# A routed-expert and delta-rule layer on one core: returned rows added two beats sooner, and tagged marks stored token by token

### What does this kernel compute?

```python
xn = layernorm(x)
# attention branch
static = xn @ W.T
k = rmsnorm(xn by heads) * k_norm_w            # q = k
per token: S = lam * S; err = v - k^T S; S = S + beta * k (x) err; o = k^T S     # v = -static
attn = layernorm(static + o) * o_norm_w + o_norm_b
# experts
p = softmax(xn @ router_w.T); the two best experts of each token, weights normed to 1
moe = sum_e relu(xn @ w_fc[e].T)^2 @ w_proj[e].T * weight[token, e]
moe = moe + relu(xn @ shared_fc.T)^2 @ shared_proj.T
out = x + attn + moe
```

### What was edited?

It has two parts. The table `FINISH` starts at beat `SLOTS_END + 2` instead of `+ 4`: the eight groups are added in beats 77 to 84 instead of 79 to 86. And the tile `tagged` is laid out with the pair outermost: the 142 marks of one pair (a token of each partition) lie one behind the other, where before neighbouring marks were eight elements (16 bytes) apart. TensorE's moving operand is contiguous with it. VectorE still computes in the old order, and its two results go out with a stride of 142 elements (284 bytes). The row marks, which TensorE loads as weights, stay as they are.

```diff
-FINISH = {j: n for n, j in enumerate(range(SLOTS_END + 4, len(PLAN))) if n < NF}
+FINISH = {j: n for n, j in enumerate(range(SLOTS_END + 2, len(PLAN))) if n < NF}
...
-        tagged = [marks(2 * SLOTS, OHC) for n in range(2)]
+        tagged = [marks(OHC, 2 * SLOTS) for n in range(2)]
...
-                v.tensor_tensor(tagged[u][:, 0:SLOTS, :], slot_mark[u], per_pair(tag, SLOTS), ALU.mult).then_inc(marked, 1)
-                v.tensor_scalar(tagged[u][:, SLOTS:2 * SLOTS, :], slot_mark[u], lane[:, :], None, ALU.mult).then_inc(marked, 1)
+                v.tensor_tensor(tagged[u][:, :, 0:SLOTS].rearrange("p c s -> p s c"), slot_mark[u], per_pair(tag, SLOTS),
+                                ALU.mult).then_inc(marked, 1)
+                v.tensor_scalar(tagged[u][:, :, SLOTS:2 * SLOTS].rearrange("p c s -> p s c"), slot_mark[u], lane[:, :], None,
+                                ALU.mult).then_inc(marked, 1)
...
-                    ins = mm(psname, row_mark[n % 2][:, :, j], tagged[n % 2][:, :, j],
+                    ins = mm(psname, row_mark[n % 2][:, :, j], tagged[n % 2][:, j, :],
                              start=(n == 0 and j == 0), stop=(n == OHN - 1 and j == OHC - 1))
```

### Where does the old version spend its time?

The page is one execution under the profiler, slowest core; times in us unless marked ns, Lnnn a source line. Parts: engine busy times, 40 slices in busy tenths (PEclk is TensorE's granted clock), DMA queues, the critical chain, the costliest instruction groups (busy, mean ns, idle before and its releaser), DMA issues.

```text
span 452.1 us, 10040 instructions
## 1 busy us (share of the span) xinstructions
PE 378.2 (84%) x3172; PEld 284.0 (63%) x3172; DVE 354.2 (78%) x731; ACT 315.8 (70%) x842; POOL 186.6 (41%) x200
## 2 busy tenths in 40 slices
PE   0479989998999889998888899988898888787980
PEld 0347877786988566665556666656666566565770
DVE  5869884698899978899779889979888972333796
ACT  2777856363768478778667878767788778878660
POOL 5075000050648665555555654545656453220000
PEclk9999989998999899999999999999999999999895
DMA  8510020061334333233322332332333243109315
GB/s 226 165 47 1 1 70 2 0 217 35 100 100 129 94 95 106 84 98 101 95 77 80 102 106 81 102 102 77 100 99 99 85 115 93 42 21 289 95 42 133
DMA packets 37826, 41.89 MB, mean 93 GB/s; under 512 B 5168, under 2 KB 26032, under 8 KB 37648
## 3 DMA queue, kind: packets, MB, share of 16 engines
q1 hardware_dynamic: 28752, 29.83, 22.7%
q0 software_dynamic: 4544, 9.32, 7.1%
q10 hardware_dynamic: 4480, 2.10, 1.8%
HBM read 32.38 MB, written 8.85 MB: 91 GB/s over the span
## 4 chain that ended last, share of the span: by engine, by line
PE 49%; DVE 23%; ACT 16%; issue 9%; DMA 1%; ACTq 0%; DVEq 0%
PE ps L1334 14%; PE ps L1432 8%; PE ps L1370 6%; ACT xn L782 5%; DVE tmp L1131 4%; PE ps L1357 4%; DVE xs L1230 4%; PE ps L1420 4%; DVE tmp L1150 4%; PE ps L1489 3%; PE ps L1475 2%; ACT sh L690 2%; DVE xn L1049 2%; PE ps L1320 2%; DVE R L1172 2%
## 5 line engine op out<-in xcount | busy, mean ns | idle before, releaser
L606 POOL DMA_INDIRECT slot_y<-slot_sb,dest_of x71 | 84.8, 1194 | 122.9 <-ACT slot_sb L845 118.2
L684 ACT ACTIVATE sh<-ps 128x512 f32<-128x512 f32 x103 | 61.4, 596 | 84.7 <-PE ps L1334 84.6
L600 POOL DMA_INDIRECT slot_sb<-table,row_of x71 | 78.2, 1102 | 71.3 <-DVE row_of L1104 47.6
L1334 PE MATMUL ps<-slot_sb,wst 128*128 128x128 f32 x568 | 80.0, 285 | 8.8 <-issue 4.4
L1172 DVE TENSOR_TENSOR R<-ps,same 128x512 f32<-128x512 f32 x64 | 43.9, 687 | 53.7 <-PE ps L1489 53.6
L1334 PEld LDWEIGHTS ps<-slot_sb,wst 128*128 128x128 f32 x568 | 70.2, 193 | 19.5 <-issue 14.0
L1131 DVE TENSOR_TENSOR tmp<-ps,GY 128x1024 f32<-128x1024 f32 (+3 forms) x88 | 74.8, 876 | 8.9 <-PE ps L1432 8.2
L1370 PE MATMUL ps<-pj_sb,sh 128*128 x568 | 76.6, 279 | 0.0
L1370 PEld LDWEIGHTS ps<-pj_sb,sh 128*128 128x128 f32 x568 | 72.6, 199 | 0.6 <-issue 0.6
L782 ACT COPY xn<-ps 32x128 f32<-32x128 f32 x256 | 65.4, 255 | 4.8 <-PE ps L1475 2.6
L1150 DVE SCALAR_TENSOR_TENSOR tmp<-tmp,powr 128x1792 f32<-128x1792 f32 (+13 forms) x56 | 67.9, 1213 | 0.3
(11 more groups left out here) (170 smaller groups left out, 474.9 us busy)
## 6 DMA issues: line engine op xcount, KB each, us to landing
wst<-fcT SPq DMA_DIRECT2D x71, 256.0 KB
table<-xn SPq DMA_DIRECT2D x4, 512.0 KB, 3.2
pj_sb<-pjT SPq DMA_DIRECT2D x1, 2048.0 KB, 8.9
KT<-slot_y SPq DMA_DIRECT2D x8, 256.0 KB, 4.5
tmp<-slot_y SPq DMA_DIRECT2D x8, 256.0 KB, 5.2
slot_sb<-table,row_of POOLq DMA_INDIRECT x71, 3.2
slot_y<-slot_sb,dest_of POOLq DMA_INDIRECT x71, 2.3
xs<-x SPq DMA_DIRECT2D x8, 128.0 KB, 4.4
```

The lines of the kernel that those rows point to most:

```text
L600: g.indirect_dma_start(out=xg[t % XG], out_offset=None, in_=table, in_offset=bass.IndirectOffsetOnAxis(ap=row_of[:, t:t + 1], axis=0)).the ...
L606: g.indirect_dma_start(out=slot_y, out_offset=bass.IndirectOffsetOnAxis(ap=dest_of[:, t:t + 1], axis=0), in_=ys[t % NY], in_offset=None).t ...
L684: a.activation(hr[n % 2], psH[n % 2], ACT.Relu).then_inc(h_relu, 1)
L1334: ins = mm(psH[n % 2][:, f * P:f * P + P], w[:, f * P:f * P + P], of, start=True, stop=True)
```

### How fast was the old version?

| what | measured |
|---|---|
| TensorE matmul, share of the span | 378.2 us, 84% |
| VectorE, share of the span | 354.2 us, 78% |
| ScalarE, share of the span | 315.8 us, 70% |
| from 50 to 108 us: VectorE's slot marks times tag (L1022), 8 of 568 elements | 3.6 us, 449 ns each |
| the same: slot marks times lane (L1023), 8 of 568 elements | 2.9 us, 364 ns each |
| the same: row marks (L1020), 8 of 1024 elements | 5.5 us, 686 ns each |
| the same: a float32 product of 4096 elements (L1032) | 4.4 us |
| the same, chain of waits: eight passes of a shared expert's layer (L1334, float32) | 0.89 us |
| rows coming back into KT (L510), from issue to landing | 4.5 us, median of 8 |

### What was predicted before the run?

TensorE's finds were taken to bound 58 to 92 us, then VectorE as slack ran out, and VectorE the tail from 422 us: 452.5 - 3.5 - 4.6 = 444.4 us. It predicted 444.5 us, range 439.5 to 449.5.

### What happened to the run time?

The edit cost 4.8% of the run time.

The changed kernel takes 474.94 us, the median of 4 runs (473.5 to 476.03), against 453.48 us before (median of 4 runs; three of them gave the 452.5 us above). The ratio is 1.0475, with a 95% interval of 1.0418 to 1.0531. The profiled execution took 473.98 us, its span is 472.2 us, and the mean granted TensorE clock is 0.948.

A forecast was written before the change was run, and what follows sets the result against it.

The forecast's parts named there:

- the price of the strided writes: VectorE's two products, 58 to 92 us: from 0.45 and 0.36 to about 0.65 us each, 4 us more in all.
- the range of 10 us: Whole kernel: forecast time of 444.5 us, between 439.5 and 449.5 us.
- The rival that it named: Strided writes three times as dear, last find 5 us later, state delayed, end 458 us; slower by over 1%: 0.04.
- A chance of 0.04 for slower: Whole kernel slower by over 1%: 0.04, against 0.86 for faster by over 1% and 0.10 for within 1%.
- the finds: TensorE, 58 to 92 us: contiguous marks cut a find from 2.05 to about 1.2 us, giving back 6.8 us.
- VectorE as the bound: 58 to 92 us: sooner finds use up VectorE's slack; last marks at about 86 us, some 3.5 of 6.8 us left.
- the tail: VectorE from 422 to 448.54 us: two finishes of 2.31 us move into room in beats 77 and 78, saving 4.6 us.

### Why was the prediction wrong?

**The main cause.** Eight times, VectorE multiplies a batch of 568 zeros and ones (71 for each of eight pairs) by the tag and by the lane, and a find, eight matmuls on TensorE, reads the two products. The change makes VectorE write its two products across the pairs, each 2-byte mark 284 bytes from the last one. Such a product of 568 marks takes 2.58 us (by tag) and 2.79 us (by lane), before 0.45 and 0.36. The product by lane, added to the unchanged kernel and written into free scratch in that pattern, took 2.68 us, and 0.36 us side by side. With the new layout alone the kernel took 4.9% more (ratio 1.0487, interval 1.0441 to 1.0533). With the whole change, but the products written pair by pair, so that only the reads have a stride (of 16 bytes), it took 450.35 us against 454.05 us before, less than before (ratio 0.9924, 0.9898 to 0.9949). So the layout costs nothing by itself; the order in which VectorE writes it is the loss.

**How the loss reaches the end.** From one operation of the chain to the next, the eight batches cost VectorE 34.1 us more (17.2 for the tag products, 16.9 for the lane products). Before, it waited 6.8 us for finds within the stretch, and it was done 5.2 us before the last find ended, of which 0.8 are left. So 34.1 - 6.8 - 4.4 = 22.9 us should reach the last find. It ends 23.2 us later (114.03 us, before 90.85), of which 1.3 us came before the stretch, as the first batch began at 57.60 us instead of 56.27; the account is within about a microsecond of the rest. Why it began later isn't known; with the layout alone it began at 56.57 us. Names, fetches and the expert weights hang on that find, and VectorE's operation on the recurrent state in beat 77, the first beat into which the change puts an addition, is later by 23.0 us.

**The step that failed: the price of the strided writes.** The prediction took the two products at about 0.65 us each, the rate of a contiguous float32 product, 4 us more in all, because it saw in the stride only the loss of a fast rate. They were 2.58 and 2.79 us, 34 us more in all on the chain. No row before the change had a strided 2-byte write, so the term had no measured ground, and the range of 10 us was far too narrow for it. The rival that it named (a write three times as dear, put at 1.3 us more a batch, though three times the 0.81 us of the two products would add 1.6) pointed the right way but was too small as well: the products became six and eight times as dear, and the chain grew by 34.1 / 8 = 4.3 us a batch. A chance of 0.04 for slower was not earned by any row.

The Trainium skill, in "Vector Engine (DVE) Microarchitecture Reference", section 5.2, has a row of its own for 32-bit results, measured on a two-source operation: an output alone that steps 24 words each element runs at 2.50 ns an element, against 1.05 contiguous. The runs here agree in kind: float32 at 71 words took 1.23 us for 568, 2.2 ns each, though at steps of 8 and 16 words it took only 1.4 ns. For 2-byte results at the same 284 bytes the measured price was twice that of float32, 4.7 ns.

**The step that was right in kind and wrong in size: the finds.** Contiguous marks were to bring a find from 2.05 to 1.2 us, held there by the weight loads at 139 ns each. With the marks written pair by pair, at a granted clock of 1.00 from 89 to 90 us, the last find took 0.51 us, 64 ns from one matmul to the next: the weight loads, whose records are 144 ns long, overlap (eight in 0.64 us) and didn't bound it at 139 ns. In the changed kernel seven of the eight finds came behind a wait for VectorE. Four, the last one among them, took 0.73 to 0.74 us at a granted clock of 1.00, and four took 1.15 to 1.17 us at 0.50 to 0.53. The stride of 16 bytes had cost TensorE a factor of four. The Trainium skill says of SBUF ("SBUF — State Buffer", the box on cachelines under the DMA port swizzle) that accesses within a 16-byte line run at the full rate and each crossing into another line is penalised, eight bfloat16 to the line; here 257 ns with a line for each column, 64 ns without, agrees. The weights, whose marks lay 16 bytes apart too, don't show it to that degree: their loads of 128 columns came 80 ns apart.

**The step that fell with it: VectorE as the bound.** That the sooner finds would turn VectorE's slack into the bound was foreseen, with the last marks at 86 us. The forecast's own numbers don't give that: VectorE's last marks came at 85.7 us before, and 4 us more work against 6.8 us of waits puts them at 82.9. With the real prices VectorE was the bound even when it wrote pair by pair. Its products then cost 8.8 us more, which makes 85.7 - 6.8 + 8.8 = 87.7 us, and the last marks came at 87.6. TensorE waited 9.1 us for VectorE, and the last find ended 1.1 us sooner than before although the finds were about 1.5 us shorter each.

**The step that held, and what it missed: the tail.** Two additions of returned rows were to leave the end for idle room in beats 77 and 78, for 4.6 us. From the state of beat 77 to VectorE's last operation it was 36.25 us before and 31.3 us after, 4.9 us saved, and the state was not held up (it still waited 0.95 us for TensorE in beat 78). What was missed is the next in line. ScalarE issues its 16 stores only behind its own last work, one every 0.49 us or so, from 462.74 to 470.52 us, while VectorE ends at 467.30. So the span ends 4.9 us behind VectorE and not 2.9. Before, ScalarE had begun at 439.88 us and issued its last store at 450.16, behind VectorE's end at 449.23, for whose results it waited. With the sooner additions alone and twelve of these stores issued by SyncE, the end was again 2.9 us behind VectorE, where the additions alone had left 4.95. The sooner additions alone gave a ratio of 0.9961 (0.9938 to 0.9984), about 1.8 us of the 4.6.

**The clock was not the cause.** TensorE's granted clock fell from 0.95 to 0.80 from 56 to 92 us and from 0.92 to 0.62 from 92 to 114 us, where it waited for VectorE. But TensorE wasn't on the chain of waits there: VectorE's operations carried it from 57.60 us to the last find. From the last find to the state of beat 77 it was 322.13 us before and 321.95 us with the whole change; with the layout alone it was 324.12 us, with a granted clock of 0.72 from 113 to 118 us, where both others had 1.00, so a slow start can have cost that run up to 2 us; that this is the reason isn't shown.

**What stays open.** Why a 2-byte write costs twice a 4-byte one, and why 284 bytes cost 4.7 ns where 16 to 64 bytes cost 2.7, was not settled. That a 2-byte write is a read and a write back of a wider unit would fit the factor of two, but no run shows it.

### What carries over to other kernels?

When a layout is turned for a reader, look at both orders, that of the layout and that in which the writer walks it: put the stride on the writer's reads (here 16 bytes, 0.73 and 1.18 us a product instead of 2.79 and 2.58), or measure one instruction of the writer in the new pattern before the kernel is built on it. A term for which no row of the profile has the same element size, direction and stride is unknown, and the range has to say so. When work is taken from the last engine, ask which queue ends next: an issue queue behind an engine's own last work can take back a good part.

### What did the runs show of the hardware?

- VectorE, 2-byte inputs side by side, one source, 2-byte results: 0.6 ns an element side by side, 0.95 at 4 bytes (0.54 us for 568), 1.6 at 8, 2.6 to 2.8 at 16, 32 and 64 bytes, 4.7 at 284 bytes. Float32 results: 0.9 side by side, 1.4 at 32 and 64 bytes, 2.2 at 284 bytes.
- VectorE, a stride on the read of a one-source product costs less: 0.75 us for 568 elements read at 16 bytes and written side by side, 1.3 ns each, where a write at 16 bytes cost 2.7 ns.
- TensorE: bfloat16 marks of 142 columns passed at 257 ns a matmul with columns 16 bytes apart, and at 64 ns contiguous, with weights still read at 16 bytes in both (granted clock 1.00).
- Stores of 64 KB issued by ScalarE followed one another at about 0.49 us (16 from 462.74 to 470.52 us).
